# Moving register loads within a macro's program, and three mask layouts to ScalarE, in a graph attention layer

### What does this kernel compute?

```python
hf = nfeat @ W_fc;  h = hf.reshape(N, H, D)
el = einsum('nhd,hd->nh', h, attn_l);  er = einsum('nhd,hd->nh', h, attn_r)
e  = leaky_relu(el[src] + er[dst], 0.2)
m  = segment_max(e, dst)                      # where finite, else 0
ex = exp(e - m[dst]);  a = ex / segment_sum(ex, dst)[dst]
agg  = segment_sum(a[:, :, None] * h[src], dst)
gat  = agg.reshape(N, H * D) + bias
indeg = segment_sum(ones, dst)
esum = segment_sum(efeat @ W_e + b_e, dst)
out  = gat + hf / (indeg + 1)[:, None] + esum / maximum(indeg, 1)[:, None]
return layernorm(x + out)
```

### What was edited?

TensorE's slot is turned round: the bank numbers of macro u are loaded at the head of its slot, then come `to_edges(u)`, the turns and maxima of u + 1, and the sums of u (no longer those of u - 1); `turn_el` is one macro further ahead. In the cyclic order the steps stay as they were, and the register load goes from between `maxima_to_nodes` and the sums to between `turn_el` and `to_edges`. VectorE loads its table columns after the node values are out (`ktab`) and after `fd` (`gtab`), instead of at the slot's head and before the products. ScalarE takes the gathered `el` ahead of its wait for `fd`, and it lays out `kf_rep`, `kb_rep` and `start_rep`, which VectorE did.

```diff
 # TensorE
-            def sums(m, r, round_m):
-                banks = columns(ENG.PE, btab, m, MC + 1, 1, MC + 1)
+            def bank_values(m):
+                return columns(ENG.PE, btab, m, MC + 1, 1, MC + 1)
+            def sums(m, r, round_m, banks):
...
-            def slot(u, rn, rm, round_m, begin):
-                if not begin:
-                    to_edges(u)
-                if rm is not None:
-                    sums(u - 1, rm, round_m)
-                if begin:
-                    turn_el(u + 1, rn)
-                    to_edges(u)
+            def slot(u, r, rn, round_u, begin, ahead):
+                banks = bank_values(u)
+                to_edges(u)
                 if begin:
                     turn_runs(u + 1)
                     turn_S(u + 1, rn)
                     maxima_to_nodes(u + 1, rn)
+                sums(u, r, round_u, banks)
+                if ahead:
+                    turn_el(u + 2, r)
...
 # ScalarE
+            def place_starts(m):
                 act.wait_ge(el_turned, m + 1)
                 nc.scalar.activation(startS[:, :], start_t, ACT.Copy).then_inc(starts_placed, 1)
+            def masks(m):
+                cols = bass.ds(m * MC, MC)
+                for rep_, table in ((kf_rep, kmask[:, 1, cols]), (kb_rep, kmask[:, 2, cols])):
+                    nc.scalar.activation(rep_[:, :, :], table.unsqueeze(1).to_broadcast([P, H, MC]),
+                                         ACT.Copy).then_inc(masks_laid, 1)
+            def starts(m):
+                act.wait_ge(el_turned, m)
+                nc.scalar.activation(start_rep[:, :, :], startT[:, bass.ds(m * MC, MC)].unsqueeze(2)
+                                     .to_broadcast([P, MC, H]), ACT.Copy).then_inc(starts_laid, 1)
...
                 stage_er(u)
+                if begin:
+                    take_el(u + 1, rn)
                 act.wait_ge(fac_exponent_ready, u + 1)
                 nc.scalar.activation(fac[:, :], fd[:, :], ACT.Exp).then_inc(fac_ready, 1)
                 if begin:
-                    take_el(u + 1, rn)
+                    place_starts(u + 1)
                     place_ST(u + 1, 0)
                 weights(u, r)
                 if begin:
                     place_ST(u + 1, 1)
+                    masks(u + 1)
+                    if ahead:
+                        starts(u + 2)
                     widen(u + 1, rn)
...
 # VectorE
-                ks = columns(ENG.DVE, ktab, ...)      # head of the slot; now after the copy to carry
...
                 nc.vector.tensor_tensor(fd[:, :], fl[:, 0, :], fl[:, 1, :], ALU.subtract).then_inc(fac_exponent_ready, 1)
+                gs = columns(ENG.DVE, gtab, u, MC, GMAX)
                 if main and begin:
                     add_in(u - 1, ks)
...
                 dve.wait_ge(edge_weights_ready, u + 1)
-                gs = columns(ENG.DVE, gtab, u, MC, GMAX)
                 for c in range(MC):
...
-                if begin:
-                    masks(u + 1)
                 if ahead:
                     build(u + 2, r)
-                    starts(u + 2)
```

More of the change, by code:

```diff
@@ L666, in _ @@
             maxima_to_nodes(0, 0)
-            slot(0, 1, None, None, True)
+            turn_el(1, 1)
+            slot(0, 0, 1, G16, True, True)
             with pe.Fori(0, LOOPS) as i:
                 for j in range(RING):
-                    slot(i * RING + (1 + j), j, j, i * G16 + G16, True)
+                    slot(i * RING + (1 + j), (1 + j) % RING, j, i * G16 + (1 + (1 + j) // RING) * G16, True, True)
             for u in range(LOOPS * RING + 1, NM):
-                slot(u, (u + 1) % RING, (u - 1) % RING, ((u - 1) // RING + 1) * G16, u + 1 < NM)
-            sums(NM - 1, (NM - 1) % RING, ((NM - 1) // RING + 1) * G16)
+                slot(u, u % RING, (u + 1) % RING, (u // RING + 1) * G16, u + 1 < NM, u + 2 < NM)
             pe.wait_ge(biases_loaded, 48)
@@ L788, in widen, with slot @@
                 nc.scalar.activation(S[:, r, :, :], Sb[:, r, :, :], ACT.Copy).then_inc(onehots_widened, 1)
-            def slot(u, r, rn, begin):
+            def slot(u, r, rn, begin, ahead):
                 stage_er(u)
+                if begin:
+                    take_el(u + 1, rn)
                 act.wait_ge(fac_exponent_ready, u + 1)
@@ L800, in slot @@
                     place_ST(u + 1, 1)
+                    masks(u + 1)
+                    if ahead:
+                        starts(u + 2)
                     widen(u + 1, rn)
             act.sem_inc(node_values_at_edges, 1)
+            nc.scalar.activation(start_rep[:, :, :], startT[:, 0:MC].unsqueeze(2).to_broadcast([P, MC, H]),
+                                 ACT.Copy).then_inc(starts_laid, 1)
+            masks(0)
             take_el(0, 0)
+            place_starts(0)
+            starts(1)
             place_ST(0, 0)
@@ L807, in _ @@
             widen(0, 0)
-            slot(0, 0, 1, True)
+            slot(0, 0, 1, True, True)
             with act.Fori(0, LOOPS) as i:
                 for j in range(RING):
-                    slot(i * RING + (1 + j), (1 + j) % RING, j, True)
+                    slot(i * RING + (1 + j), (1 + j) % RING, j, True, True)
             for u in range(LOOPS * RING + 1, NM):
-                slot(u, u % RING, (u + 1) % RING, u + 1 < NM)
+                slot(u, u % RING, (u + 1) % RING, u + 1 < NM, u + 2 < NM)
             def turned_edges(b, h):
@@ L978, in _ @@
             dve.sem_inc(sums_added, 1)
[L980 to L990, removed]
             def build(m, r):
@@ L1041, in slot @@
             def slot(u, r, main, begin, ahead):
[L1044 to L1048, removed]
                 soft = Chain(dve, soft_steps, u * SOFT)
-                er_k0 = er_tab[:, bass.ds(k0 * H, H)]
                 mu_v = mu.rearrange("p (c w) -> p c w", w=H + 1)
@@ L1085, in slot @@
                 soft.done(nc.vector.tensor_copy(carry[:, :], MH[:, :, MC - 1]))
+                if main:
+                    ks = columns(ENG.DVE, ktab, u - 1, MC + 1, KD)
+                else:
+                    ks = columns(ENG.DVE, ktab, u, 1, KD)
+                k0 = ks[-1]
+                er_k0 = er_tab[:, bass.ds(k0 * H, H)]
                 soft.done(nc.vector.tensor_tensor(fz[:, 0, :], m_old[:, :], er_k0, ALU.add))
@@ L1143, in slot @@
                 assert soft.n == SOFT, soft.n
-                if begin:
-                    masks(u + 1)
                 if ahead:
                     build(u + 2, r)
-                    starts(u + 2)
-            masks(0)
-            starts(0)
             dve.wait_ge(iota_placed, 1)
@@ L1163, in _ @@
             build(1, 1)
-            starts(1)
             slot(0, 0, False, True, True)
```

### What did one profiled run look like?

The page is one execution under the profiler, slowest core; times in us unless marked ns, Lnnn a source line. Parts: engine busy times, 40 slices in busy tenths (PEclk is TensorE's granted clock), DMA queues, the critical chain, the costliest instruction groups (busy, mean ns, idle before and its releaser), DMA issues.

```text
span 1181.0 us, 32765 instructions
## 1 busy us (share of the span) xinstructions
PE 804.2 (68%) x8240; PEld 677.3 (57%) x8241; DVE 745.4 (63%) x2673; ACT 503.4 (43%) x2248; POOL 792.4 (67%) x825
## 2 busy tenths in 40 slices
PE   6236777676767767776777676777676767775663
PEld 6225666565656655555566555656565656564663
DVE  5637565757575756575657565666665666664794
ACT  4244444444434343435343535353535353532276
POOL 3577777777777777777777777767777767700461
PEclk9657877786878877878788778787886777887897
DMA  7533434343434444444344444444443434422153
GB/s 211 142 76 94 128 100 120 95 125 95 124 96 124 115 105 102 120 102 118 98 122 111 109 102 118 105 109 108 110 121 99 107 103 105 111 64 74 32 144 89
DMA packets 179776, 127.91 MB, mean 108 GB/s; under 512 B 27702, under 2 KB 166998, under 8 KB 179622
## 3 DMA queue, kind: packets, MB, share of 16 engines
q1 hardware_dynamic: 151206, 70.01, 21.1%
q0 software_dynamic: 25248, 54.96, 20.2%
q10 hardware_dynamic: 3168, 1.57, 0.5%
HBM read 119.83 MB, written 6.60 MB: 107 GB/s over the span
## 4 chain that ended last, share of the span: by engine, by line
DVE 31%; PE 21%; issue 18%; DVEq 9%; ACT 8%; ACTq 5%; POOL 5%; DMA 2%; SPq 0%; POOLq 0%
PE ps_pair L601 9%; DVE rows L1135 8%; DVEq L345 7%; PE ps_t L579 6%; DVE Sb L994 5%; POOL G L475 5%; ACT el_now L775 3%; ACTq L345 3%; ACT ST L762 3%; ACTq L773 2%; PE ps_st L629 2%; DVEq L1135 1%; DVE upmax L1065 1%; DVE MH L1069 1%; DVE muH L1059 1%
## 5 line engine op out<-in xcount | busy, mean ns | idle before, releaser
L475 POOL DMA_INDIRECT G<-node_table,srcT x782 | 744.4, 952 | 263.2 <-issue 228.5
L601 PE MATMUL ps_pair<-rows,S 128*128 128x265 f32 x1664 | 481.2, 458 | 0.0
L601 PEld LDWEIGHTS ps_pair<-rows,S 128*128 128x128 f32 x1664 | 383.6, 234 | 85.2
L1135 DVE TENSOR_TENSOR rows<-G,ps_e 128x128 f32<-128x128 f32 x832 | 171.4, 280 | 85.5 <-issue 85.5
L794 ACT ACTIVATE fac<-fd 128x8 f32<-128x8 f32 x52 | 10.8, 209 | 361.7 <-DVE fd L1092 361.7
L762 ACT ACTIVATE ST<-ps_st 128x1024 bf16<-128x1024 bf16 x104 | 105.5, 1016 | 100.7 <-PE ps_st L629 97.0
L596 PE MATMUL ps_pair<-zeros_b 128*128 128x265 bf16 x52 | 19.6, 378 | 187.6 <-DVE rows L1135 166.4
L775 ACT ACTIVATE el_now<-G 128x8 f32 x832 | 95.8, 201 | 116.3 <-issue 63.8
L1002 DVE TENSOR_TENSOR acc<-acc,ps_pair 128x265 f32 x104 | 44.9, 431 | 150.2 <-PE ps_pair L601 140.5
L994 DVE TENSOR_TENSOR Sb<-ps_e,dlocT 128x2048 bf16<-128x2048 f32 x52 | 118.5, 2280 | 0.0
L596 PEld LDWEIGHTS ps_pair<-zeros_b 128*128 128x128 bf16 x52 | 5.3, 103 | 192.5 <-DVE rows L1135 190.7
(11 more groups left out here) (201 smaller groups left out, 853.4 us busy)
## 6 DMA issues: line engine op xcount, KB each, us to landing
rows<-edge_attr SPq DMA_DIRECT2D x832, 64.0 KB
G<-node_table,srcT POOLq DMA_INDIRECT x782
node_table<-acc SPq DMA_DIRECT2D x12, 272.0 KB
G<-x SPq DMA_DIRECT2D x6, 448.0 KB, 4.6
G<-node_table SPq DMA_DIRECT2D x6, 448.0 KB, 5.5
out<-S SPq DMA_DIRECT2D x6, 448.0 KB, 3.3
acc<-x ACTq DMA_DIRECT2D x6, 256.0 KB, 7.2
acc<-x SPq DMA_DIRECT2D x6, 256.0 KB, 6.7
```

Source lines behind the costliest of these rows:

```text
L475: nc.gpsimd.indirect_dma_start(out=G[:, t % GR * TW:(t % GR + 1) * TW], out_offset=None, in_=node_table[:, :], in_offset=bass.IndirectOffs ...
L601: nc.tensor.matmul(o, S[:, r, c, :], rows[:, r, c, 0:ROW], start=c == 0, stop=True, skip_group_check=True).then_inc(columns_summed, 1)
L1135: nc.vector.tensor_tensor(rows[:, r, c, HF:EX].rearrange("p (h d) -> p h d", d=DH), G[:, bass.ds(gs[c], D)].rearrange("p (h d) -> p h d", ...
```

### How long did it take before?

| | |
|---|---|
| profiled execution | 1182.8 us, span 1181.0 us |
| mean granted TensorE clock | 0.784 |
| TensorE / VectorE / ScalarE / GpSimd busy | 804.2 / 745.4 / 503.4 / 792.4 us |
| first and last `to_edges` start (macros 0 and 51) | 83.82 and 1073.24 us |
| `to_edges` of macro 50 starts | 1061.32 us |
| last gather issued, until | 1032.55 us |
| last add of the macro loop ends | 1098.43 us |
| waits of VectorE's add for the sums, 400 to 1000 us | 70.6 us |

### Faster or slower?

Run time went down by 3.5%.

The kernel after takes 1143.24 us (median of four, 1141.18 to 1145.43) against 1183.93 us for the kernel before on the same chip: a ratio of 0.9654, interval 0.9633 to 0.9676, 40.7 us faster. The profiled execution of after has a span of 1141.6 us, 39.4 us less than before; the mean granted clock of TensorE went from 0.784 to 0.770.

A forecast was written before the change was run, and what follows sets the result against it. The engines' ring, 19.4 us a macro, was taken as the limit; at 18.4 it would fall under the gathers' 18.8. The loop ending near 1063.5 instead of 1098.4 saves 35 us, 32 kept: 1152 us, range 1141 to 1177.

The forecast's parts named there:

- The change of limit: Ring of TensorE, VectorE and ScalarE, 19.4 us a macro, falls to 18.4, under the gathers' 18.8; the gather queue becomes the limit.
- Where the gain stops: Last gather near 1021 us, to_edges of macro 50 near 1030 instead of 1061.3, loop end near 1063.5 instead of 1098.4.
- Which part does it: TensorE's 4.04 us register load moves from before the sums to before to_edges; ScalarE's el_now is ready before the sums end.
- The size of the new ring: Per macro: to_edges to first products ready 4.6 us, sums 9.9, turn_el 0.4, load beyond overlap about 3.5; total 18.4.
- The drain: After to_edges of macro 50: 18.4 us for one more ring, about 15 for products, sums and adds, ending near 1063.5.
- The lower clock: TensorE with denser work may be granted a lower clock, so 32 us of the 35 us gain were kept.
- The slower way: Sums still start late after to_edges, with the 4.04 us load wholly before it: 22.0 us a macro, about 1310 us; slower 0.06.

### Why was the prediction right, and which of its steps were not?

The prediction said that the cycle of steps that TensorE, VectorE and ScalarE share (their ring, 19.4 us from one macro's `to_edges` to the next) was the limit before, that the change brings it under the pace of GpSimd's gathers (18.8 us a macro), and that the end then follows from the gathers: 1152 us, 1141 to 1177. Measured were 1143.24 us, inside the range and 2 us from its lower end.

**The change of limit: right, and it is the cause of the gain.** The main cause is that ScalarE takes `el_now` (its copy of the gathered `el` of the next macro) ahead of its wait for `fd`, which shortens the ring below 18.8 us, so that GpSimd's unstalled gathers set the pace. In the kernel before with this move alone the time is 1150.1 us, against 1183.7 for the kernel before beside it: about 34 of the 41 us. That the limit changed is shown by leaving out every second gather beyond the first 64: the kernel before hardly moves (1179.81 us), the kernel after falls to 1017.2 us.

**Where the gain stops: right.** Gathers at 1.253 us each were to end near 1021 us, `to_edges` of macro 50 to start near 1030 and the loop to end near 1063.5. Measured were 1018.4, 1029.85 and 1060.8. That the middle one fits so closely is in part chance: the gathers ended 2.6 us earlier than forecast, and from there to `to_edges` it took 11.5 us in place of about 9.

**Which part does it: weighted wrongly.** The prediction built its new ring around TensorE's 4.04 us register load and gave ScalarE's `el_now` half a sentence. With the load alone put back between maxima and sums the kernel still takes 1146.3 us, 3 us from the full change and with an interval (0.9671 to 0.9716) that overlaps that of the full change (0.9633 to 0.9676). With `el_now` alone put back it takes 1324.5 us. Before, `el_now` waited for `fd`, then took a 1.02 us register load and 16 copies, and reached TensorE about when the sums ended or later: TensorE waited for it 50 us in the 600 us from 400 to 1000, although the load already delayed the sums. Once the load is moved in front of `to_edges`, a late `el_now` is followed by the whole load, 22.3 us a macro. So the rest of the change without an early `el_now` is a loss; the load's move all by itself was not run.

**The size of the new ring: 18.4 us predicted, 16.3 measured** in the kernel after with half of the gathers beyond the first 64. The prediction's sum was 4.6 us from `to_edges` to the first products, 9.9 for the sums, 0.4 for `turn_el` and 3.5 for the load in the open, that is with TensorE idle. In that run, on average over macros 1 to 51, it is 5.6 us from `to_edges` to the start of the sums, 8.5 for the sums (at a mean granted clock of 0.832) and 2.1 from their end to the next `to_edges`, 1.9 of which is idle time until the load is done: 16.2 in all. So the load was put 1.6 us too high and the sums 1.4 us, and the first stretch 1.0 us too low.

The load was mis-sized because its start follows `el_now`, and not the end of the sums and `turn_el` as the prediction had it. In the kernel after and in the same kernel with gathers left out or with `el_now` put back, the load that follows a `turn_el` begins 0.05 to 0.59 us after the last copy of the `el_now` which that `turn_el` waits for, in every macro. An early `el_now` thus lets the load run under the sums, in part or wholly, and a late one leaves it in the open. In every fourth macro the load also takes only about 1.36 us in place of 4.04. The load for the last macro has no `turn_el` ahead of it: it began at 1038.2 us while the sums ran until 1042.0, and `to_edges` started at 1042.38. TensorE's sequencer was there about 4 us ahead of its engine. The Trainium skill (TensorE: Matmul & The Clock Gate, "Architectural detail: the array is 16× 32×32, not 1× 128×128") states an engine queue 64 deep, which fits a sequencer that runs ahead of some of the 64 instructions of the sums (32 matmuls and 32 weight loads). The error cost the forecast nothing, because 16.3 and 18.4 are both under 18.8.

**The drain: 33.4 us predicted from `to_edges` of macro 50 to the last add, 30.9 measured.** At the end no gather is waited for, and there the rest of the change is worth something: with `el_now` alone ahead in the kernel before, the same stretch takes 36.9 us. From the end of the last gather to the last add it is 46.2 us in that kernel, 44.0 in the kernel after with TensorE's load alone put back, and 42.4 in the kernel after. By these profiles, one of each kernel, the load's place is worth 1.6 of the 3.8 us, and VectorE's loads, the masks and the rest of the change 2.2; how these divide was not tried.

**The lower clock: the clock fell, the loss did not come.** The mean granted clock of the profiled runs went from 0.784 to 0.770 (other runs of the kernel before lie between 0.775 and 0.790), but the matmuls of the sums took 449 ns on average against 458 before, and in a loop paced by GpSimd they are not the limit. The 3 us held back for it were too cautious.

**The slower way: not here, but real.** The prediction's strongest way to a slower kernel had the load standing wholly in front of `to_edges`, 22.0 us a macro and about 1310 us (2.6 us more in each of 51 macros would be about 1317). With `el_now` put back, 22.3 us a macro and 1324.5 us were measured. But what came late was `el_now`; the prediction had let the sums start late, and they did not.

### What carries over to other kernels?

Where two loops run side by side, first find the pace of the one that the change doesn't touch: it bounds the gain, and every saving past it is idle time (here 16.3 us under 18.8 brings no more than 18.8, but for the drain). A register load moved out of one gap can stand in the open at the next place if a wait stands ahead of it there (22.3 us a macro here), so bring forward what it would wait for first. After such a change the next microsecond is in the gathers, 1.25 us each, and not in the engines that were tuned.

### What did the runs show of the hardware?

- A load of 17 registers took 1.35 to 1.39 us on VectorE, but on TensorE 4.03 to 4.09 us in 39 macros and 1.36 to 1.38 us in macros 4, 8, 12 and so on to 48 (1.55 to 1.57 in macro 0), the same instruction from the same table, and the same macros in all seven profiles. TensorE's table has 17 numbers a macro, so just these rows start at a multiple of four numbers; VectorE's rows start 16 numbers apart and all do. That the start of the row decides fits every one of these loads, but was not tried: a table with 20 numbers a macro would test it.
- A load of a single register took VectorE 0.56 us (macro 0). The Trainium skill (DMA: Bandwidth & Descriptors, "Latency and other measured facts") puts the floor of a `tensor_load` at about 600 ns, and this load is close to it.
- An indirect gather took GpSimd mostly 0.94 to 0.95 us and a gap of 0.30 us. The gap was there with no wait before it, 231.4 us in 759 gaps.
- TensorE's granted clock rose to 0.832 in the kernel after with half of the gathers left out, whose matmuls are the same in 126 us less time, and was 0.735 in the run with `el_now` put back. Two kernels of nearly the same time, the kernel after (1143.5 us when profiled) and the same with TensorE's load put back (1144.1 us), had 0.770 and 0.811, so the time of the kernel alone does not tell the clock.
